# Exponential of the next score tile issued after, instead of before, the copies of projected keys, values and queries

**Profile.** One profiled execution on the slowest core, in us unless ns is written; L12 is line 12 of the kernel. 1 busy time (PEld: TensorE's weight loads), 2 busy tenths in 40 slices (PEclk: granted clock), 3 DMA queues, 4 the chain that ended last, 5 costly groups with the idle time before them and its releaser, 6 DMA issues. The chain is left out here.

```text
span 7200.0 us, 97337 instructions
## 1 busy us (share of the span) xinstructions
PE 6332.5 (88%) x36802; PEld 4566.4 (63%) x36802; DVE 3954.3 (55%) x6934; ACT 2705.0 (38%) x5567; POOL 2428.4 (34%) x2928
## 2 busy tenths in 40 slices
PE   4888888888888888888889999998999899999899
PEld 3666666666666666666747777753332566777666
DVE  5677667666666766776534444426651444444322
ACT  3444444344444444434315555521555112222211
POOL 3666656666665666666500000002000001111100
PEclk8888888888888888888899999996999899999999
DMA  0000000000000000000000000000000101111200
GB/s 26 4 4 1 4 4 4 4 4 1 4 4 4 4 1 4 4 4 1 1 22 10 13 14 11 8 18 6 1 1 1 47 21 67 67 67 68 78 6 6
DMA packets 33869, 112.44 MB, mean 16 GB/s; under 512 B 4224, under 2 KB 9600, under 8 KB 33408
## 3 DMA queue, kind: packets, MB, share of 16 engines
q1 hardware_dynamic: 33408, 106.21, 4.3%
HBM read 104.10 MB, written 2.10 MB: 15 GB/s over the span
## 5 line engine op out<-in xcount | busy, mean ns | idle before, releaser
L630 POOL TENSOR_TENSOR d_kq<-d_kq,d_tot 128x256 f32<-128x256 f32 x896 | 681.9, 782 | 1165.0 <-PE d_lpd L298 1155.0
L298 PE MATMUL d_lpd<-d_kq,d_kF 128*128 128x128 f32 x3584 | 551.0, 301 | 227.5 <-POOL d_tot L632 226.4
L704 DVE COPY_PREDICATED d_MA<-d_pairs,d_lpd 128x512 f32<-128x512 int32 x448 | 396.4, 885 | 468.3 <-PE d_lpd L298 465.8
L298 PEld LDWEIGHTS d_lpd<-d_kq,d_kF 128*128 128x128 f32 x3584 | 492.7, 212 | 243.1 <-POOL d_tot L632 241.7
L555 ACT ACTIVATE d_Xs<-d_xy 128x256 f32<-128x256 f32 x384 | 147.5, 384 | 1167.5 <-PE d_xy L394 1167.5
L394 PEld LDWEIGHTS d_xy<-d_Tm,d_MA 128*128 128x128 f32 x3072 | 445.4, 213 | 206.2 <-issue 193.5
L692 DVE SCALAR_TENSOR_TENSOR d_qkv<-d_raw,d_wts,d_qkv 128x512 f32<-128x512 f32 x576 | 544.1, 945 | 27.0 <-ACT d_qkv L506 13.3
L394 PE MATMUL d_xy<-d_Tm,d_MA 128*128 128x64 f32 x3072 | 440.7, 292 | 6.7 <-ACT d_TT L520 5.2
L1634 DVE TENSOR_REDUCE r_nm<-r_rows 128x2 f32<-128x1024 f32 x256 | 302.6, 1220 | 195.1 <-PE r_rows L1489 194.6
L976 POOL TENSOR_TENSOR f1rstd<-f1var,mhalf 128x4 f32<-128x4 f32 x4 | 4.0, 1010 | 1097.3 <-DVE f1var L1001 1097.3
L1497 PE MATMUL r_cols<-r_qT,r_kT 32*128 32x512 f32 x1024 | 361.6, 636 | 14.0 <-ACT r_pT L1570 12.8
(11 more groups left out here) (395 smaller groups left out, 14122.2 us busy)
## 6 DMA issues: line engine op xcount, KB each, us to landing
e_wts<-in_w3all SPq DMA_DIRECT2D x64, 897.0 KB, 4.5
d_wts<-in_headw SPq DMA_DIRECT2D x16, 583.5 KB, 3.8
c_wqo<-in_wqo SPq DMA_DIRECT2D x32, 256.0 KB, 2.6
f3ws<-in_f3w SPq DMA_DIRECT2D x17, 384.0 KB, 8.3
f2ws<-in_f2s SPq DMA_DIRECT2D x16, 256.0 KB, 6.4
f2qs<-in_f2q SPq DMA_DIRECT2D x16, 256.0 KB, 7.0
f1ws<-in_f1w SPq DMA_DIRECT2D x8, 384.0 KB, 6.5
f0ws<-in_f0w SPq DMA_DIRECT2D x6, 384.0 KB, 5.9
```

What stands on the lines that cost most here:

```text
L298: last = nc.tensor.matmul(out[:, :, k], kF[:, u % 2, ch_(k)], moving[:, :, k, :, 1], start=True, stop=True)
L630: nc.gpsimd.tensor_tensor(v, v, bc(t_l[:, :, 0], 2, h), ALU.mult)
L704: nc.vector.copy_predicated(into, bc(mh(pairs[:, lv], h), 1, 2), lpd[:].rearrange("p (x m h) -> p x m h", x=2, h=h)).then_inc(masked, 1)
```

**Old kernel.**

- median of 3 executions: 7202.93 us (7201.85 to 7226.27)
- the profiled execution's own time: 7201.85 us
- its span in the profile: 7200.0 us
- TensorE matmul busy, whole span: 6332.5 us (88%)
- VectorE busy, whole span: 3954.3 us (55%)
- ScalarE busy, whole span: 2705.0 us (38%)

**Computes.**

```python
q = (hidden_states @ Wq.T).reshape(b, s, NH, HD).transpose(0, 2, 1, 3)
k = (hidden_states @ Wk.T).reshape(b, s, NKV, HD).transpose(0, 2, 1, 3)
v = (hidden_states @ Wv.T).reshape(b, s, NKV, HD).transpose(0, 2, 1, 3)
k_rep = jnp.repeat(k, NH // NKV, axis=1)
v_rep = jnp.repeat(v, NH // NKV, axis=1)
scores = jnp.einsum('bhqd,bhkd->bhqk', q, k_rep)
scores = jnp.where(causal, scores, neg)
attn = jax.nn.softmax(scores, axis=-1)
out = jnp.einsum('bhqk,bhkd->bqhd', attn, v_rep).reshape(b, s, NH * HD)
return out @ Wo.T + bo
```

**Change tried.** In each step ScalarE's exponential for step n + 1 stands behind the copies of that step's extras, instead of ahead of them. No instruction is added or removed, and no other engine's list changes. Extras occur in steps 1 and 3 of a head (queries, 31 of 32 heads), and in every fourth head also in steps 0 and 2 (keys) and 4 and 5 (values).

```diff
@@ -1259,8 +1259,6 @@
                             act.wait_ge(o_mm, n - 1)
                         w = P * min(4, t + 1 - 4 * k)
                         nc.scalar.activation(pT[:, n % 2, k * GRP:k * GRP + w], tp[:, b, 0:w], ACT.Copy).then_inc(tp_read, 1)
-                    if n + 1 < STEPS:
-                        probs(n + 1)
                     for table, which, g in extras[n]:
                         if table is key_at:
                             keys(which, g)
@@ -1268,6 +1266,8 @@
                             values(which, g)
                         else:
                             queries(which, g)
+                    if n + 1 < STEPS:
+                        probs(n + 1)
                 heads_out(STEPS - 1)
```

**Effect.** New time over old: 1.0108, so slower.

The changed kernel takes 7294.35 us (median of 4 executions, 7283.07 to 7300.23), the kernel before 7214.6 us beside it (4 executions, 7201.85 to 7229.61). The ratio is 1.0108, 95% interval 1.008 to 1.0136: slower by 1.1%, some 78 us. The profiled execution of the changed kernel took 7311.82 us, with a span of 7310.0 us.

What follows compares the result with a forecast made beforehand. TensorE was taken to bound the causal attention stage; 74 us from query turns and 5 us from second value turns, about 79 us on some 7203 us, gave 7282 us, range 7264 to 7302.

Steps and rivals of the forecast that it cites:

- That TensorE bounds the stage: Causal attention stage: TensorE is busy 910.90 of 913.00 us, so any wait put in front of it is added whole.
- The first query turn of a head: Transposes wait for the late 896-wide exponential and load near 4261.3 instead of 4259.94 us: 1.35 us of idle TensorE.
- The second query turn: The 768-wide exponential ends near 4268.4 us, moving the next transposes from 4267.45 to about 4268.47: 1.0 us.
- 74 us for 31 heads: Both query turns together cost 2.35 to 2.4 us in each of the 31 heads that have them.
- Turns in which keys are projected and the first of values hidden: Key turns and first value turn: long products and short exponentials follow, so the late exponential should stay hidden.
- the second of values 0.7 us seven times: Second value turn, 640 wide with three tiles of products: adds 0.7 us seven times, 5 us.
- The way to no slowdown: Transposes have more slack than traced, or TensorE's idle shortens something behind it: time near 7203 us; same given 0.03.
- That the new gaps might lower the clock: New TensorE gaps could lower the granted clock now and then; the upper bound, 7302 us, leaves some room.
- All other stages keep their times: Outside the causal attention stage (3792 to 4705 us), no stage's time changes.
- The sum: Causal attention stage: query turns' 74 us and second value turns' 5 us make about 79 us.

**Why the prediction was right.**

The main cause: ScalarE works through its list in order, so the exponential put behind the copy of a projected tile cannot start before TensorE has finished the projection. TensorE, which sets the stage's time, has too little work left behind the projection to cover copy and exponential, and stands idle in front of the next transposes. The causal attention stage grew from 912.0 to 988.5 us, and TensorE's waits for the exponential grew from 3.5 to 76.6 us. The steps of the forecast, one by one:

- **That TensorE bounds the stage, so that each wait is added whole: right.** It was busy 910.9 of 913.0 us before. 73.1 us of new waits made the stage 76.5 us longer; 1.3 us of the 76.5 lie in its first step, which ran at a lower clock. Hardly anything was won back: 0.05 us in the step behind each query turn.
- **The first query turn of a head, 1.35 us: right.** Query turns are the two steps of a head in which part of the next head's queries is projected. Forecast was an exponential starting about 0.48 us after the copy's start and ending 1.10 us later. In the changed kernel it starts 0.49 us after, is read out by 1.58 us after the copy's start, and the step is 1.35 us longer (4.26 against 2.91 us), of which 1.27 us show as idle time of the weight loads.
- **The second query turn, 1.0 us: right**, 4.48 against 3.46 us, 1.02 us more.
- **74 us for 31 heads: slightly too high.** With the reordering confined to key and value steps the stage grew by 5.7 us, which leaves 70.8 us for the query turns, 2.28 us a head, where 2.35 to 2.4 us had been forecast. The two steps that follow the query turns are each 0.05 us shorter than before (4.00 against 4.05 us, 3.46 against 3.51 us), 3 us in all.
- **Turns in which keys are projected and the first of values hidden, the second of values 0.7 us seven times: right.** With only these steps reordered, the second value step took 0.69 us longer (4.76 against 4.07 us), and only 7 of 28 turns made TensorE wait.
- **The way to no slowdown, more slack than the trace shows: did not happen, and slack is what decides.** A 512-wide copy of data that were already there, put ahead of every such exponential, added 57 us of ScalarE work and 1.2 us to the stage, all of it in the first step, at the lower clock: the exponential has room to be 0.5 us late. With only the wait for the projection put ahead of the exponential the stage grew by 42.1 us; the real copy behind that wait makes up the rest of the 76.5.
- **That the new gaps might lower the clock: they did not.** Behind the first step the granted clock of the stage is 1.00 before and after, the full 2.4 GHz, with gaps of 1.27 and 0.94 us in 31 of 32 heads. The one drop lies ahead of the changed steps: after 2.9 us of idle TensorE the stage's first 2.5 us ran at 1.2 GHz in the changed kernel, and at 2.4 GHz in the kernel before, after the same idle stretch. The Trainium skill, "TensorE: Matmul & The Clock Gate", Part 1, says that "the default state is throttled, and activity releases the throttle". This stage only shows that gaps of 1.27 us and less, in work this dense, did not bring the throttle back, and that a gap of 2.9 us was followed by the lower clock in one of these two traces and not in the other.
- **All other stages keep their times: not so in the profiled executions.** The next attention stage, which is rotary, was longer there, as follows; nothing ties that to the change.

The sum was 79 us for the stage, and it grew by 76.5. The whole kernel's time was forecast at 7282 us and came out at 7294.35 us, the ratio of 1.0108 standing for 78 us. The 12 us between are no error in the stage: the forecast started from a median of 7202.93 us over three executions of the kernel before; a fourth made it 7214.6 us, and 13 others had a median of 7209.77 us. In the two profiled executions the spans differ by 110.0 us, of which the stage explains 76.5. The stretch behind it, from the last addition of the causal stage through a feed-forward part to the last addition of the rotary attention stage, took 887.6 us before and 911.5 us after, 23.9 us more. No instruction there is changed, and with the causal stage as good as untouched (913.2 us, the kernel with the copies of ready data) it took 908.4 us.

That the transposes follow the end of the exponential's read so closely (4303.47 to 4303.52 us) is how such a wait is recognised. The Trainium skill, "Perfetto Trace Analysis", section "DVE / Act Engine Instruction (TENSOR_ADD, Activation, etc)", puts the reported end of a ScalarE instruction at the moment when its bytes are written and its semaphore update is pushed; the 0.05 us seen here agree with it.

**What to carry to other kernels.**

On an engine that works through its list in order, put first what another engine needs soonest and whose inputs are there, and put a wait for fresh TensorE output behind it. To price a reordering, take what TensorE has left to do behind the instruction waited for, and set it against what the reordered engine must do after that: only the excess costs, here 1.35, 1.02 and 0.69 us in three places and nothing in the other three. When the work behind the wait is reordered on TensorE to cover it, look at who else shares the PSUM banks: here, with the scores put behind the projections, 13.3 us of new bank waits are why 23.7 us came back and not 38.

**What the hardware showed besides.**

The rotary attention stage, which comes after the changed one, has no fixed length. Windows view over the same part of it, the kernel before:

```profile
4891.00:5598.00 707.00, 658.50 (x3469) 229.89 (x3469) 354.47 (x384) 330.62 (x625) 58.56 (x71) 0.91 0.01 2
```

the changed kernel:

```profile
4971.00:5701.00 730.00, 680.43 (x3472) 236.37 (x3472) 354.12 (x384) 330.73 (x625) 58.69 (x71) 0.87 0.01 2
```

the kernel with copies of ready data ahead of the exponential:

```profile
4888.00:5616.00 728.00, 679.44 (x3468) 235.76 (x3468) 353.45 (x384) 330.65 (x625) 58.25 (x71) 0.87 0.01 2
```

and the one with the change in key and value steps only:

```profile
4896.00:5606.00 710.00, 661.90 (x3471) 231.83 (x3471) 354.12 (x384) 330.89 (x625) 58.27 (x71) 0.90 0.01 2
```

The same instructions take 707 to 730 us, and the longer stretches are those with the lower granted clock (0.87 against 0.91). DVE and ACT are busy as long in all four. The kernel with copies of ready data, whose stage ahead had kept its length, has one of the long ones, so a long stretch here does not need a slower attention stage ahead. These 23 us are most of the spread between executions of the kernel before (7201.85 to 7229.61 us). Its whole time goes with the clock in the same way: of 13 executions, the six with a mean granted clock of 0.916 took 7201.54 to 7209.77 us, the two with 0.913 took 7223.23 and 7226.3 us. The changed kernel took 7283.07 us at 0.916, 73 to 82 us more, and at 0.913 it took 7300.23 us and, profiled, 7311.82 us, 74 to 89 us more. What makes the clock lower in one execution and not in another was not settled. For a difference of 1%, the length of the touched stage inside the trace is therefore the sharper measure than one execution's whole time.
